# A decoder's expert router: the one-hot row by rounding, three copies of it, and biases in three bf16 parts

### Which function is being tuned?

```python
def _L0_ffn_ref(x, Wg, bg, We, be):
    ...
    probs = jax.nn.softmax(x @ Wg + bg, axis=-1)
    idx = jnp.argmax(probs, axis=-1)
    p = jnp.take_along_axis(probs, idx[..., None], axis=-1)[..., 0]
    e_idx = idx % We.shape[0]
    h = jax.nn.relu(jnp.einsum('bsd,edf->besf', x, We) + be[None, :, None, :])
    onehot = jax.nn.one_hot(e_idx, We.shape[0], dtype=x.dtype)
    out = jnp.einsum('besf,bse->bsf', h, onehot) * p[..., None]
    return out
...
x = x + _L0_attn_ref(_layernorm(x, axis=-1), ...)
x = x + _L0_xattn_ref(_layernorm(x, axis=-1), ctx_1024, ctx_1024, ...)
x = x + _L0_ffn_ref(_layernorm(x, axis=-1), L0_ffn_Wg, L0_ffn_bg, L0_ffn_We, L0_ffn_be)
x = x + _L1_attn_ref(...)
x = x + _L1_xattn_ref(...)
x = x + _L1_ffn_ref(...)
```

### What was edited?

The row from the index: `lidx` is 128 minus the index. Adding -4.5 and then 1.5 x 2^26 rounds to a multiple of 8; subtracting that constant and `lidx` again leaves a number that is compared with a ramp of -8 to -1, three times over, so the row has 24 columns. The turned row is copied once, as bf16, and serves the bias matmul (24 rows) and the trip through DRAM (the first 8). The biases are split once into three bf16 parts by VectorE at step 36, and placed in 24 rows of `b_exp` by three loads at step 40.

```diff
-    small_read=-52, rows_store=-30, mask_bits=26, mask_turn=32, mask_bias=35,
+    small_read=-52, rows_store=-30, mask_bits=26, mask_turn=32, mask_bias=35, b_parts=36, b_load=40,
...
-        b_exp = sb("b_exp", [P, P])
+        b_nat, b_rest = sb("b_nat", [E, P]), sb("b_rest", [E, P])
+        b_parts = sb("b_parts", [E, 3, P], BF16)
+        b_exp = sb("b_exp", [P, P], BF16)
...
-        hot = ring("hot", 2, [P, 2, E])
-        hotT, hotTb = ring("hotT", 2, [P, S]), ring("hotTb", 2, [E, S], BF16)
+        hot = ring("hot", 2, [P, 2, 3 * E])
+
+        hotT = ring("hotT", 2, [P, S], BF16)
...
-            sp.dma_start(b_exp[0:E, :], a["L0_ffn_be"]).then_inc(ld_ff, 16)
+            sp.dma_start(b_nat[:, :], a["L0_ffn_be"]).then_inc(ld_ff, 16)
...
-                sp.dma_start(hotscr[b % 2], hotTb[b % 2][:, :]).then_inc(hot_stored, 16)
+                sp.dma_start(hotscr[b % 2], hotT[b % 2][0:E, :]).then_inc(hot_stored, 16)
...
+                if step == AT["b_load"]:
+                    sp.wait_ge(b_split, 1)
+                    for j in range(3):
+                        sp.dma_start(b_exp[E * j:E * j + E, :], b_parts[:, j, :]).then_inc(b_ld, 16)
...
+                pool.iota(erev[:, :].rearrange("p (j e) -> p j e", e=E), pattern=[[0, 3], [1, E]], base=-E, channel_multiplier=0,
+                          allow_small_or_imprecise_dtypes=True)
...
-                copy(hotT[b % 2][0:E, :], spot("ff_hturn")[0:E, :])
-                copy(hotTb[b % 2][:, :], spot("ff_hturn")[0:E, :]).then_inc(hotT_ready, 1)
+                copy(hotT[b % 2][0:3 * E, :], spot("ff_hturn")[0:3 * E, :]).then_inc(hotT_ready, 1)
...
-                    ins = tr(ps[0:E, P * t:P * t + P], hot[b % 2][:, t, :], ident[:, :])
+                    ins = tr(ps[0:3 * E, P * t:P * t + P], hot[b % 2][:, t, :], ident[:, :])
...
+                if b == 0 and t == 0:
+                    pe.wait_ge(b_ld, 48)
...
+            def expert_biases():
+
+                link(dve.tensor_copy(b_parts[:, 0, :], b_nat[:, :]))
+                link(tt(b_rest[:, :], b_nat[:, :], b_parts[:, 0, :], ALU.subtract))
+                link(dve.tensor_copy(b_parts[:, 1, :], b_rest[:, :]))
+                tt(b_parts[:, 2, :], b_rest[:, :], b_parts[:, 1, :], ALU.subtract).then_inc(b_split, 1)
...
+                link(ts(lmod[:, 0:2], lidx[:, :], -4.5, 1.5 * 2.0 ** 26, ALU.add, ALU.add))
+                link(stt(lmod[:, 2:4], lmod[:, 0:2], 1.5 * 2.0 ** 26, lidx[:, :], ALU.subtract, ALU.subtract))
                 for t in range(2):
-                    ins = ts(lhit[:, t, :], iota_rev[:, :], lidx[:, t:t + 1], None, ALU.is_equal)
-                link(ins)
-                dve.tensor_reduce(hot[b % 2][:, :, :], lhit[:, :, :].rearrange("p t (g e) -> p t e g", e=E),
-                                  AX.X, ALU.max).then_inc(hot_ready, 1)
+                    ins = ts(hot[b % 2][:, t, :], erev[:, :], lmod[:, 2 + t:3 + t], None, ALU.is_equal)
+                ins.then_inc(hot_ready, 1)
```

More of the change, by code:

```diff
@@ L202, in decoder @@
         lexp = ring("lexp", 2, [P, 2, D])
-        lge, lhit = sb("lge", [P, 2, P]), sb("lhit", [P, 2, P])
+        lge, lmod = sb("lge", [P, 2, P]), sb("lmod", [P, 4])
+        erev = sb("erev", [P, 3 * E])
         lidx = sb("lidx", [P, 2])
@@ L323, in decoder @@
         zm_ready, relu_done = sem("zm_ready"), sem("relu_done")
+        b_split, b_ld = sem("b_split"), sem("b_ld")
         sg_psum = sem("sg_psum")
@@ L1596, in _ @@
                     mask_bias()
+                if step == AT["b_parts"]:
+                    expert_biases()
                 for b in due(step, AT["max_neg"], B):
```

### What did one profiled run look like?

The page is one execution under the profiler, slowest core; times in us unless marked ns, Lnnn a source line. Parts: engine busy times, 40 slices in busy tenths (PEclk is TensorE's granted clock), DMA queues, the critical chain, the costliest instruction groups (busy, mean ns, idle before and its releaser), DMA issues.

```text
span 555.4 us, 11151 instructions
## 1 busy us (share of the span) xinstructions
PE 440.9 (79%) x3631; PEld 272.2 (49%) x3631; DVE 369.1 (66%) x1437; ACT 285.7 (51%) x722; POOL 281.7 (51%) x638
## 2 busy tenths in 40 slices
PE   2465889888879989898989999998999955669770
PEld 1243325444446546464655556444433543558660
DVE  5941775888886796979687875776861278724441
ACT  2112135677756676848575655766666556202210
POOL 8154644563736576675655565646126300045874
PEclk9999999999999999999999999999999975588886
DMA  7004431433531324142323233142800050001332
GB/s 185 19 22 103 113 97 40 126 89 71 134 99 56 89 90 132 39 117 62 96 60 95 60 96 89 31 116 71 248 29 4 2 151 1 1 24 30 44 37 21
DMA packets 49609, 41.47 MB, mean 75 GB/s; under 512 B 4792, under 2 KB 44176, under 8 KB 49552
## 3 DMA queue, kind: packets, MB, share of 16 engines
q1 hardware_dynamic: 45558, 38.39, 25.2%
q0 software_dynamic: 2816, 2.10, 2.8%
q10 hardware_dynamic: 1178, 0.27, 0.3%
HBM read 24.59 MB, written 15.76 MB: 73 GB/s over the span
## 4 chain that ended last, share of the span: by engine, by line
PE 44%; DVE 27%; POOL 9%; ACT 9%; issue 7%; DMA 2%; POOLq 0%; ACTq 0%; DVEq 0%
PE pv_ps L1128 8%; PE st_ps L1113 6%; DVE mx L1527 6%; PE work_ps L1193 5%; ACT probs_all L827 5%; PE st_ps L1100 4%; POOL out L726 3%; DVE junk L1531 3%; PE score_ps L1087 3%; PE work_ps L1040 2%; DMA out<-zT_all,ids 2%; PE work_ps L1067 2%; PE work_ps L1055 2%; PE work_ps L1025 2%; DVE zm L1585 1%
## 5 line engine op out<-in xcount | busy, mean ns | idle before, releaser
L827 ACT ACTIVATE probs_all<-st_ps 128x512 f32<-128x512 f32 x256 | 143.2, 594 | 46.6 <-PE st_ps L1113 45.7
L1531 DVE CUSTOM_DVE_ANT_0 junk<-score_ps,mask 128x256 bf16<-128x256 f32 x256 | 94.4, 418 | 41.5 <-PE score_ps L1087 41.0
L1087 PE MATMUL score_ps<-stk_all 48*128 48x256 bf16 x512 | 92.8, 289 | 12.2 <-DVE mx L1527 10.1
L1527 DVE TENSOR_REDUCE mx<-score_ps 128x2 f32<-128x512 f32 x128 | 83.7, 679 | 27.1 <-PE score_ps L1087 26.0
L1113 PE MATMUL st_ps<-stk_all 51*128 51x256 bf16 x512 | 82.7, 276 | 8.2 <-ACT probs_all L827 7.4
L1128 PE MATMUL pv_ps<-probs_all,vx 128*18 128x256 f32 x1024 | 68.6, 386 | 0.0
L1113 PEld LDWEIGHTS st_ps<-stk_all 51*128 51x128 bf16 x512 | 37.0, 95 | 50.1 <-issue 26.7
L1087 PEld LDWEIGHTS score_ps<-stk_all 48*128 48x128 bf16 x512 | 35.1, 96 | 31.1 <-DVE mx L1527 23.0
L1100 PE MATMUL st_ps<-mbias,identb 128*128 128x512 bf16 x128 | 43.0, 384 | 8.5 <-ACT probs_all L827 6.2
L618 POOL TENSOR_SCALAR shift<-mv_all 128x2 f32<-128x2 f32 x40 | 9.5, 237 | 54.9 <-DVE mv_all L1406 54.3
L781 ACT ACTIVATE z_all<-x_all,shift,inv_root 128x128 f32<-128x128 f32 x64 | 27.9, 490 | 17.8 <-POOL shift L621 17.7
(11 more groups left out here) (358 smaller groups left out, 1015.6 us busy)
## 6 DMA issues: line engine op xcount, KB each, us to landing
stk_all<-kscr SPq DMA_DIRECT2D x32, 192.0 KB
stk_all<-qscr SPq DMA_DIRECT2D x32, 192.0 KB
hotw<-hotscr SPq DMA_DIRECT2D x8, 512.0 KB, 4.2
kscr<-kparts SPq DMA_DIRECT2D x16, 192.0 KB, 2.1
qscr<-qparts SPq DMA_DIRECT2D x16, 192.0 KB, 2.1
kscr<-kparts SPq DMA_DIRECT2D x16, 128.0 KB, 2.1
qscr<-qparts SPq DMA_DIRECT2D x16, 128.0 KB, 2.1
ctx_in<-in_ctx SPq DMA_DIRECT2D x8, 128.0 KB, 3.3
```

Source lines behind the costliest of these rows:

```text
L827: act.activation(probs[n % 12][:, :, :], st_ps[n % 2][:, :], ACT.Exp, scale=SCALE).then_inc(exp_done, 1)
L1087: ins = mm(score_ps[n % 2][:, S * i:S * i + S], qst[k % 3][r0:r0 + MROW, t, P * qt:P * qt + P], kst[k % 3][r0:r0 + MROW, t, :], start=True ...
L1527: dve.tensor_reduce(mx[k % 2][:, qt, 2 * pair:2 * pair + 2], s2, AX.X, ALU.max).then_inc(s_maxed, 1)
L1531: ins = dve.tensor_tensor_reduce(junk[m % 2][:, i, :], s2[:, i, :], mask[:, qt, :], 1.0, -3.0e38, ALU.mult, ALU.max, mx[k % 2][:, qt, h:h ...
```

### What were the times without the change?

| | before |
|---|---|
| median of 3 runs | 557.01 us (556.53 to 558.42) |
| profiled execution | 557.17 us, span in the trace 555.4 us |
| busy PE, DVE, ACT, POOL | 440.9, 369.1, 285.7, 281.7 us |
| chain that ended last | PE 44%, DVE 27%, POOL 9%, ACT 9%, issue 7%, DMA 2% |

### What did the forecast say?

The prediction took a chain of waits passing between VectorE and TensorE as the bound. Terms 1.7 + 2.6 - 0.8 = 3.5 us, cut to about 3.0 us for waits for scores, gave 554.0 us, range 551.0 to 556.8 us.

### Faster or slower?

New time over old: 0.9937, so faster.

The changed kernel takes 554.25 us, the median of 13 runs (550.53 to 555.73), against 557.22 us for the kernel before, also of 13 (555.16 to 561.04). The ratio is 0.9937, with a 95% interval of 0.9914 to 0.9959: 557.22 x 0.0063 = 3.5 us less, between 2.3 and 4.8 us. The profiled execution took 552.33 us, its span in the trace is 550.6 us. A ratio and its interval are worked out from all timed runs but those over 1.5% above the fastest of their kernel (here one run, at 563.30 us, of the kernel with the new row alone), and a ratio can differ from the quotient of the two medians by up to 0.0044.

What follows compares the result with a forecast made beforehand.

Steps and rivals of the forecast that it cites:

- the bias matmul in bf16: TensorE, ahead of the expert matmuls in both halves: 0.22 us falls to 0.06 us, 0.16 us x 16 = 2.6 us less.
- The one-hot row: VectorE, per batch: 1.03 us on the chain becomes 0.81 us, 0.2 us less, 1.7 us in eight batches.
- waits for scores: Some of the VectorE share should vanish in these, so the 3.5 us sum became about 3.0 us off.
- A new small operation: VectorE, one-hot row: the nearest existing small operation takes 0.36 us in the mean and once held the chain 0.46 us.
- The split of the biases: VectorE, once: four small linked operations for the bias parts add about 0.8 us.
- the three loads of the parts: Added once: three small loads for the bias parts, with 24 steps to land; no time given.
- The second ScalarE copy: ScalarE loses one copy of 8x256 per batch, mostly beside the chain; no time credited.
- The way to the other side: VectorE's linked operations cost 0.46 us each, split 1.8 us, TensorE's gain absorbed: near 560 us; slower given 0.08.

### Why was the prediction right, and where its terms were off?

The forecast was 554.0 us, 3.0 us off; measured were 554.25 us and a ratio of 0.9937, which is 2.3 to 4.8 us off.

**Main cause: the bias matmul in bf16, about 2.5 us.** Each batch goes through the experts in two halves of 128 tokens. Ahead of a half's eight expert matmuls, the float32 bias matmul holds TensorE for 0.22 us and the bf16 one for 0.06 us. ScalarE's wait for the expert matmuls of a batch falls from 3.35 to 3.04 us, and 0.31 us x 8 batches = 2.5 us. This time is on the path in full: with the float32 bias matmul issued five times the kernel before took 574.45 us, a ratio of 1.0296, and 1.80 us more per batch, which is 8 x 0.225 us; with five in bf16 the changed kernel came to 1.0009, and ScalarE's wait grew by 0.44 us per batch only. The forecast had 0.16 us for each of 16 matmuls, 2.6 us, with the chain on TensorE each time: this step held in size and place.

**The one-hot row: near in sum by luck, wrong in both factors.** The forecast took 0.2 us per batch, on the path in all eight, 1.7 us, and struck off 0.5 us of its whole sum for waits for scores.
- The size was too small. A new small operation was put at 0.36 us, after one of two elements that had that mean; the new ones take 0.16 us. That mean held waiting: the old operation takes 0.17 us in three of its eight batches and up to 0.60 us in the others, where it starts during a GpSimd subtraction and ends with it. The whole row shrinks from 1.03 us on the chain to 0.69 us.
- The place was too generous. In the first two batches VectorE sets the pace and 0.36 us each reach the path. In the later ones VectorE waits for scores from TensorE soon after, and the row alone brought 0.05 to 0.07 us per batch; with all of the row's work left out it was 0.05 us between the fifth batch and the eighth. With the bf16 matmul beside it, the row added 0.09 to 0.16 us per batch to what the matmul alone gained. The row is so worth 0.7 us in the first two batches and 0.3 to 0.9 us in the other six, 1.0 to 1.6 us in all.

The chain of waits had listed the old row in the fifth batch for 1.03 us, and the forecast read that as time to be gained. A second way was about as long there: in the changed kernel the chain leaves VectorE ahead of the fifth row and goes through TensorE's scores.

**The split of the biases costs 1.0 us**, forecast as 0.8. Four linked operations of 8x128 take 0.20, 0.28, 0.21 and 0.28 us at 123.5 us, where VectorE sets the pace: in four traces with the split, the lead or lag against the kernel before moves by about 1.0 us there. The traces show no wait for the three loads of the parts at the first bias matmul.

**The second ScalarE copy** was taken as mostly beside the path. Put back into the changed kernel, it cost 0.02 to 0.09 us per batch in the trace, at most 0.7 us in all. The time, a ratio of 0.9979 (0.9955 to 1.0003) against 0.9937 without the copy, is about 2 us longer and would fit a copy on the path; the trace does not bear that out, and the difference stays open.

**The way to the other side**, small linked operations at 0.46 us each and TensorE's gain swallowed by VectorE, did not come: they take 0.16 us, and nothing swallowed TensorE's time at the bias matmul: all of it arrived, in the run with five of them too.

With 1.3 us for the row the steps sum to 2.5 + 1.3 - 1.0 = 2.8 us, inside the measured 2.3 to 4.8 us. A pair of traces agrees, in which TensorE's clock rises late and falls once, at 143 to 147 us: the changed kernel goes from 0.2 us behind at 97 us to 2.6 us ahead at the eighth batch's ReLU, 2.8 us in all.

**What stays open.** Timed alone, the parts rank the other way: the row alone gave a ratio of 0.9953, 2.6 us less where the steps give about 1.0; the bf16 matmul and the split without the new row gave 1.0024, 1.3 us more where the steps give 1.5 us less. Both intervals exclude the sums. The kernel before without the bias matmul was 1.6 us faster where the steps give 3.5. In the traces TensorE's clock accounts for much of it: 1.9 us of early lead with the row alone, of which one fall more takes 1.0 back, and 2.5 us lost with the bf16 matmul alone.

The timed runs leave no trace, but their mean granted clock is on record: in the median 0.9445 for the row alone, 0.942 for the kernel before and 0.937 for the bf16 matmul alone. With 1.00 and 0.50 as the only levels, that is some 61, 64 and 70 us at half clock. From run to run of one kernel, 1 us more at half clock goes with 0.3 us more time (143 runs of nine kernels). By this estimate the clock gives 0.9 us of the row's 1.6 us gap and 1.7 us of the matmul's 2.8 us; the rest stays open. So does whether an edit itself brings falls on: the changed kernel has 0.940, with the bf16 bias matmul five times 0.943.

### What carries over to other kernels?

A saving counts where the engine that waits for it is idle: here ScalarE stood for 3.35 us behind the expert matmuls, and each 0.16 us taken from TensorE arrived, while 0.34 us taken from VectorE, which soon waits for TensorE anyway, mostly did not. A row on the chain of waits shows what came last in that execution, not how far behind the next path was; leaving the work out once measures that. When parts are worth a microsecond or two and executions scatter by as much, compare a distance inside the traces over several equal batches with the clock level, or multiply the part by five.

### What did the runs show of the hardware?

TensorE's pace at the start differs between executions of one kernel. The first 16 value matmuls, at 88.6 us, took 1.06 us in one trace of the changed kernel and 1.91 us in another, while the profile's granted clock reads 1.00 in that stretch in both. Where it rose early, the kernel was 1.9 us ahead at 97 us. The Trainium skill, "TensorE: Matmul & The Clock Gate", Part 1 on the clock gate, says that the moment of the rise varies from run to run of the same kernel; these two traces agree.

Later the granted clock falls to 0.50, the 1.2 GHz level, for 3 to 7 us at a time, and in the second trace of the kernel before TensorE was busy all through the microsecond before the fall, 142 to 143 us. Before 440 us there is no such fall in one trace, one or two in most and three in two of them. In the first trace of the kernel before, a fall at 164 to 167 us made the first half of the experts take 3.64 us from start to start instead of the usual 2.11 us. That is 1.5 us; a longer fall, at 255 to 262 us in another trace, cost 2.5 us. One such fall can hide half of this change or more.

Operations of two elements on VectorE, alike in shape, took 0.16 us and 0.33 us in the mean in the same trace of the changed kernel. The slower group is 0.17 us in three batches. In the five others it overlaps a GpSimd subtraction of 128x256 that had started before it, and ends 0.02 to 0.03 us after that one, at 0.22 to 0.61 us. That the one waits for the other is read from these times; no run moved the GpSimd work away.
